# Projecting the next chunk's keys and queries halfway through the attention's up tiles, and normalising rows in two halves

## The edit

The keys and queries of the next chunk are projected after the fourth of the eight up tiles. The sums of squares come after the eighth, and scaling, exponentials and the running sum of the weights run at the end of the same turn. v is projected last. The second norm works in two halves of two tiles of 128 rows each, with signals of their own; so do the transposes of its rows. The high and low halves of the sums, so far in `y_hi` and `y_lo`, lie in `sum_hi` and `sum_lo`, which take the same room as `vsb` and `bnorm`. Routing steps, GpSimd's powers and scatters move to other places.

```diff
-FILLS = ["x", "stat", *SHARED_UP, "D0", "D1", *FRONT_UP, "b", "W0", "W1", "k", "q", "v"]
+FRONT_A = 4
+FILLS = ["x", *SHARED_UP, "D0", "D1", *FRONT_UP[:FRONT_A], "b", "k", "q", *FRONT_UP[FRONT_A:], "stat", "W0", "W1", "v"]
...
-        vsb = sb("vsb", [P, KD, CHUNK], F32, dense)
+        with ExitStack() as early:
+            vsb = sb("vsb", [P, KD, CHUNK], F32, early)
+        sum_hi = sb("sum_hi", [P, KD, CHUNK], F32R, dense)
...
-        bnorm = sb("bnorm", [P, TT, D], F32, dense)
+        with ExitStack() as early:
+            bnorm = sb("bnorm", [P, TT, D], F32, early)
+        sum_lo = sb("sum_lo", [P, KD, CHUNK], F32R, dense)
... TensorE
-            def turn_columns(turn, event, rows):
+            def turn_columns(turn, event, rows, ready):
                 s = bank_pair(turn, event)
-                for k in range(KD):
-                    for t in range(TT):
-                        mm = pe.transpose(...)
+                for w in range(2):
+                    pe.wait_ge(*ready[w])
+                    for k in range(KD):
+                        for t in range(2 * w, 2 * w + 2):
+                            mm = pe.transpose(...)
...
-                    pe.wait_ge(*norm2.before(turn, "xn2"))
-                    turn_columns(turn, "x", xn2)
-                if turn.front:
-                    (stat: four matmuls of ones_r with y_hi, y_lo)
+                    turn_columns(turn, "x", xn2, [norm2.before(turn, f"xn2_{w}") for w in range(2)])
...
-                    front_up(0, 1, 2, 3)
+                    front_up(0, 1)
                     if turn.shared:
                         counts()
-                    front_up(4, 5, 6, 7)
+                    front_up(*range(2, FRONT_A))
                 if turn.next:
-                    pe.wait_ge(*norm1.at(turn, "b"))
-                    turn_columns(turn, "b", bnorm)
+                    turn_columns(turn, "b", bnorm, [norm1.at(turn, "b")] * 2)
+                    pe.wait_ge(*pair_done.at(turn, "b"))
+                    for n, part in ((1, "k"), (0, "q")):
+                        proj(turn, part, (QKV0 + n * D, QKV0 + n * D + P), 3 * D, feat_hi, feat_lo)
+                if turn.front:
+                    front_up(*range(FRONT_A, FT))
+                if turn.next:
+                    (stat: four matmuls of ones_r with sum_hi, sum_lo)
                 if turn.front:
                     down(turn, (("W0", 0),), WO0, FRONT_UP, late=1)
                     down(turn, (("W1", 2),), WO0, FRONT_UP, late=1)
                 if turn.next:
-                    pe.wait_ge(*pair_done.at(turn, "b"))
-                    for n, part in ((1, "k"), (0, "q"), (2, "v")):
-                        proj(...)
+                    proj(turn, "v", (QKV0 + 2 * D, QKV0 + 2 * D + P), 3 * D, feat_hi, feat_lo)
... ScalarE, the new order of a turn
+                    hidden(turn, FRONT_UP[:FRONT_A], between)
+                    turned(turn, "b")
+                    square("k", kvsum)
+                    take("k", ksb)
+                    square("q", wsum)
+                    take("q", qsb)
+                    upper_sum("k", kvsum)
+                    upper_sum("q", wsum)
+                    hidden(turn, FRONT_UP[FRONT_A:], between, log_table)
+                    (Ln of both sums, Exp of both, Exp of k, Exp of -q: these stood at the turn's start)
+                    nc.scalar.activation(log_one[:, :], eps_c[:, 0:1], ACT.Silu)
                     take("v", vsb)
... VectorE
+                def result(w):
+                    dve.wait_ge(*pair_full.at(turn, f"W{w}"))
+                    V.tensor_tensor(x1[:, 2 * w:2 * w + 2, :], res[:, 2 * w:2 * w + 2, :],
+                                    ring[:, slot_of(turn, f"W{w}"), :, 0:D], ALU.add)...
+                    (bn_stats, bn_aggr, tensor_scalar for tiles 2w and 2w+1)
+                def rows_normed(w):
+                    dve.wait_ge(*pows.at(turn, ("n2a", "n2b")[w]))
+                    (xn2 for tiles 2w and 2w+1)
...
+                    (d, wv; scans of kvsum; attention(0); attention(1): the products of the
+                     shared tiles stand between them)
...
+                if turn.front and turn.next:
+                    first_norm(turn, 1)
+                if turn.front and turn.shared:
+                    route_select(turn)
                 if turn.front:
-                    for f in range(FT):
+                    for f in range(FRONT_A):
                         product(turn, f"S{f}")
+                        if f == 0 and turn.next:
+                            first_norm(turn, 2)
                         (ROUTING[f])
...
-            ROUTING = [(route_select,), (route_rank,), (), (), (route_slots,), (route_odds,), (route_shares,)]
+            ROUTING = [(route_rank,), (), (route_slots,), (route_odds,)]
...
                 if turn.next:
                     split_lo(turn, "b")
+                if turn.front and turn.shared:
+                    route_shares(turn)
                 if turn.next:
                     square_sum("k", kvsum)
                     square_sum("q", wsum)
                     lower_sum("k", kvsum)
                     lower_sum("q", wsum)
+                if turn.front:
+                    for f in range(FRONT_A, FT):
+                        product(turn, f"S{f}")
+                if turn.next:
+                    (ksb and qsb times rms)
+                if turn.front:
+                    result(0)
...
+                if turn.next:
+                    scans(wsum, ksb, wend, "wsum", early_rows)      # early_rows: rows_normed(0)
+                else:
+                    early_rows()
+                if turn.front:
+                    result(1)
+                    rows_normed(1)
... GpSimd
+                    power_a, power_b ahead of the eight lower halves; scatters 0 and 1 after the sixth
+                    and seventh, 2 to 5 ahead of the power of the first half, 6 to 8 ahead of that of
+                    the second
```

More of the change, by code:

```diff
@@ L272, in build @@
         norm1 = Signal(sem("norm1"), (), (), ["stats", "aggr", "ve", "u0", "u1", "ue", "scale", "b"])
[L273 to L276, removed]
+        norm2 = Signal(sem("norm2"), [f"{e}{w}" for w in range(2) for e in ("stats", "aggr", "ve", "xn2_")])
+        mid = Signal(sem("mid"), ["d", "wv", "kvsum", "kvend", "rec0", "y0", "rec1", "y1", "ylo0", "ylo1"],
+                     (), ["ksum", "qsum", "klo", "qlo", "kr", "qr", "wsum", "wend"])
         routed = Signal(sem("routed"), (), ["lg", "top", "less", "gt", "eq", "cgt", "need", "ceq", "ok", "tie", "sel", "selb",
@@ L797, in between @@
                         upper_expert(n)
-                    if turn.front and turn.shared and n == 1:
+                    if turn.front and turn.shared and n == ST + 1:
                         odds_tanh()
@@ L807, in copy_rows @@
                     act.wait_ge(id_out, scattered({"steady": turn.t, "tail": CHUNKS - 2, "last": CHUNKS - 1}[turn.kind]))
-                    act.wait_ge(*norm2.before(turn, "xn2"))
+                    act.wait_ge(*norm2.before(turn, "xn2_1"))
                     nc.scalar.copy(xrow[:, :, 0:D], xn2[:, :, :]).then_inc(*logit_out.did(turn, "row"))
@@ L846, in half_tanh @@
                                          ACT.Tanh, scale=0.5).then_inc(*logit_out.did(turn, "tanh"))
-                if turn.front:
+                if turn.shared:
+                    act.wait_ge(*pair_full.at(turn, SHARED_UP[0]))
+                    nc.scalar.copy(lgt[:, :], ring[LOGITS:LOGITS + RW, slot_of(turn, SHARED_UP[0]), 0, :]).then_inc(*logit_out.did(turn, "logit"))
+                    if not turn.front:
+                        half_tanh()
+                        copy_rows()
+                        odds_tanh()
@@ new lines, in turn_ @@
+                if turn.kind == "first":
+                    residual(*range(TT))
+                if turn.shared:
+                    hidden(turn, SHARED_UP, among_shared if turn.front else between)
+                if turn.front:
+                    for k in range(KD):
+                        act.wait_ge(*mid.at(turn, f"y{k}"))
+                        nc.scalar.copy(y_hi[:, k, :], kvsum[:, k, :]).then_inc(*rms_done.did(turn, f"yhi{k}"))
+                if turn.shared:
+                    for d in range(2):
+                        gated(d)
@@ new lines, in turn_, with take, square, upper_sum @@
+                if turn.front:
+                    hidden(turn, FRONT_UP[:FRONT_A], between)
+                if turn.next:
+                    turned(turn, "b")
+                    def take(part, to):
+                        act.wait_ge(*pair_full.at(turn, part))
+                        nc.scalar.copy(to[:, :, :], ring[:, slot_of(turn, part), :, :]).then_inc(*act_done.did(turn, part))
+                    def square(part, to):
+                        act.wait_ge(*pair_full.at(turn, part))
```

(160 more changed lines are left out.)

68 lines of the change are left out of this document (19 added, 49 removed).

## The program it belongs to

```python
def _L0_attn_ref(x, w_qkv, w_swiglu, w_out):
    qkv = _rms(x) @ w_qkv.T
    q, k, v = jnp.split(qkv, 3, axis=-1)
    q = _rms(q)
    k = _rms(k)
    w = jnp.exp(k)
    kv_cum = jnp.cumsum(w * v, axis=1)
    w_cum = jnp.cumsum(w, axis=1)
    y = jax.nn.sigmoid(q) * (kv_cum / (w_cum + 1e-06))
    uv = y @ w_swiglu.T                      # 256 -> 2 x 1024
    u, g = jnp.split(uv, 2, axis=-1)
    return x + u * jax.nn.silu(g) @ w_out.T
...
# ffn: router softmax and top 4 of 16; shared = silu_mul(x @ shared_gate_up.T) @ shared_down.T * sigmoid(...)
#      plus the sum over experts of silu_mul(x @ w_gu.T) @ w_d.T * weight
...
x = x + _L0_attn_ref(_layernorm(x), ...)
x = x + _L0_ffn_ref(_layernorm(x), ...)
```

## Where the time went without the edit

| what | value |
|---|---|
| median of 3 runs | 1082.33 us (1079.1 to 1084.7) |
| the profiled execution | 1081.48 us, span 1079.7 us |
| TensorE busy | 901.0 us (83% of the span) |
| VectorE, ScalarE, GpSimd busy | 745.0, 513.1, 559.3 us |
| one steady turn (`xn2` rows at 257.12 and again at 335.86 us) | 78.7 us |
| gate of a tile on ScalarE (silu), mean of 112 | 0.60 us |
| a pair of scans of 256 columns on VectorE | 1.39 us |
| the slots of the routing on VectorE (`route_slots`), 312.70 to 316.47 us | 3.8 us |
| the odds of the routing on VectorE (`route_odds`), 316.98 to 319.24 us | 2.3 us |

### Its profile

One profiled execution on the slowest core, in us unless ns is written; L12 is line 12 of the kernel. 1 busy time (PEld: TensorE's weight loads), 2 busy tenths in 40 slices (PEclk: granted clock), 3 DMA queues, 4 the chain that ended last, 5 costly groups with the idle time before them and its releaser, 6 DMA issues.

```text
span 1079.7 us, 20677 instructions
## 1 busy us (share of the span) xinstructions
PE 901.0 (83%) x5376; PEld 797.4 (74%) x5377; DVE 745.0 (69%) x1794; ACT 513.1 (48%) x1079; POOL 559.3 (52%) x455
## 2 busy tenths in 40 slices
PE   3189899899899899899899895639999999999920
PEld 2068778688688688787787784529989999989920
DVE  4764975975975966876867746857776767767722
ACT  4455535535545445346337322545555556556510
POOL 3041337337346356356366263826776767767740
PEclk9699999999999999999999998859999999999975
DMA  6004912003003102102102015666877877878769
GB/s 257 20 1 139 338 46 102 25 19 107 26 13 107 39 5 101 39 16 90 39 27 80 20 39 219 227 242 115 137 137 124 129 121 128 139 124 132 115 140 366
DMA packets 78480, 115.78 MB, mean 107 GB/s; under 512 B 8784, under 2 KB 66256, under 8 KB 78064
## 3 DMA queue, kind: packets, MB, share of 16 engines
q1 hardware_dynamic: 50368, 73.28, 21.1%
q0 software_dynamic: 26928, 37.90, 19.8%
q10 hardware_dynamic: 1152, 4.19, 1.0%
HBM read 59.51 MB, written 65.27 MB: 116 GB/s over the span
## 4 chain that ended last, share of the span: by engine, by line
PE 51%; issue 15%; DVE 14%; DMA 8%; POOL 6%; ACT 5%; SPq 1%; DVEq 1%; POOLq 0%; ACTq 0%
PE ring L507 37%; PE scr L507 4%; POOL listed L1476 3%; POOL hid_lo L1422 2%; DVE kvsum L1230 2%; PE ring L666 2%; DMA sum_a<-ysb,put_now 2%; DMA part<-sum_b 2%; DVE ksb L1256 2%; DVE ksb L1253 2%; DMA sum_b<-ysb,put_now 2%; PE ring L683 1%; PE scr L698 1%; DVE hid L1034 1%; PE scr L699 1%
## 5 line engine op out<-in xcount | busy, mean ns | idle before, releaser
L1422 POOL TENSOR_TENSOR hid_lo<-hid,hid_hi 128x512 fp32r<-128x512 f32 x112 | 158.4, 1419 | 210.1 <-ACT hid_hi L768 209.7
L1476 POOL DMA_INDIRECT listed<-xrow,slot_u x128 | 140.9, 1101 | 38.9 <-issue 38.8
L1488 POOL DMA_INDIRECT sum_a<-ysb,put_now x72 | 112.2, 1559 | 80.1 <-ACT ysb L928 48.2
L507 PE MATMUL ring<-y_hi,whi 128*128 128x512 f32 x256 | 107.1, 418 | 53.2 <-DVE y_lo L1261 26.7
L507 PE MATMUL ring<-whi,hid_hi 128*128 128x256 f32 x448 | 129.1, 288 | 9.8 <-POOL hid_lo L1422 8.2
L507 PE MATMUL ring<-feat_hi,whi 128*128 128x512 f32 x288 | 118.2, 410 | 12.1 <-DVE feat_lo L983 4.8
L507 PE MATMUL ring<-wlo,hid_hi 128*128 128x256 f32 x448 | 126.9, 283 | 0.0
L507 PE MATMUL ring<-whi,hid_lo 128*128 128x256 f32 x448 | 126.9, 283 | 0.0
L1488 POOL DMA_INDIRECT sum_b<-ysb,put_now x72 | 112.0, 1555 | 27.8 <-DMA sum_b<-ysb,put_now 15.6
L775 ACT ACTIVATE gate<-ring 128x512 f32<-128x512 f32 x112 | 65.9, 595 | 120.6 <-PE ring L507 119.9
L507 PE MATMUL ring<-feat_lo,whi 128*128 128x512 f32 x288 | 114.4, 397 | 0.0
(11 more groups left out here) (207 smaller groups left out, 2335.1 us busy)
## 6 DMA issues: line engine op xcount, KB each, us to landing
xg<-listed SPq DMA_DIRECT2D x144, 144.0 KB, 2.3
eraw<-w_rows SPq DMA_DIRECT2D x16, 608.0 KB, 9.7
w_rows<-w_up SPq DMA_DIRECT2D x1, 5632.0 KB, 22.4
xin<-x SPq DMA_DIRECT2D x8, 512.0 KB, 3.5
sum_b<-x SPq DMA_DIRECT2D x8, 512.0 KB, 3.0
sum_a<-xn SPq DMA_DIRECT2D x8, 512.0 KB, 2.9
part<-sum_a SPq DMA_DIRECT2D x8, 512.0 KB, 12.2
part<-sum_b SPq DMA_DIRECT2D x8, 512.0 KB, 13.9
```

What stands on the lines that cost most here:

```text
L507: mm = pe.matmul(out, lhs[a], rhs[b], start=first and n == 0, stop=last and n == 2)
L1422: G.tensor_tensor(hid_lo[:, f, :], hid[:, silu.events[turn.kind].index(event) % 2, :], hid_hi[:, f, :].bitcast(F32), ALU.subtract).then_in ...
L1476: G.indirect_dma_start(out=listed, out_offset=bass.IndirectOffsetOnAxis(ap=slot_u[:, i:i + 1], axis=0), in_=xrow[:, i % TT, :], in_offset= ...
L1488: G.indirect_dma_start(out=sums[j % SUMS], out_offset=bass.IndirectOffsetOnAxis(ap=put_now[:, at:at + 1], axis=0), in_=ysb[:, j, :], in_of ...
```

## Expected

TensorE was taken to set the pace of the dense phase. Six steady turns at +4.5 us (+27), less 3.8 us in the tail turn and about 2 us at the edges, gave net +21: 1103 us, range 1084 to 1120.

## Timing with the edit

The edit cost 3.8% of the run time.

The changed kernel takes 1122.78 us (median of 4 runs, 1121.49 to 1129.45) against 1082.38 us before: a ratio of 1.0383, with a 95% interval of 1.0339 to 1.0427. It is slower by about 41 us (3.83% of the kernel before; the medians differ by 40.4 us). The direction was forecast (1103 us); the time lies above the forecast range of 1084 to 1120 us.

A forecast was written before the change was run, and what follows sets the result against it.

The forecast's parts named there:

- six equal steady turns, and edges worth -2 us: Whole launch: each of six steady turns 4.5 us longer, +27 us together; launch edges about 2 us shorter.
- v gain time at the first chain: Launch edges: v overlaps the first chain, part of the about 2 us the edges were to gain.
- The wait for `y_lo` vanishes, 3.8 us a turn: TensorE's largest gap: VectorE reaches `y` some 5 us sooner, saving 3.8 us in each of seven turns.
- A wait of at least 3.3 us, taken as 5 us, at `b`: After the transposes of `b`: TensorE stands at least 3.3 us without the down products; 5 us taken, for routing steps on VectorE.
- bare wait: At `b`: 3.5 us from last product to `feat_lo`, plus 0.7 us gate, less 1.0 us transposes, given as 3.3 us.
- A gap of 4 us at the normalised rows: Before the normalised rows' transposes: only v, 2.7 us, still covers the chain; a 4 us gap against 0.7 us before.
- the scans of the weights ahead of the second half: On VectorE at the normalised rows: wsum scans precede the second half and give back the 0.8 us saved by halving.
- early first rows would gain little: At the normalised rows: halving them saves 0.8 us, which the wsum scans give back.
- A steady turn 4.5 us longer: Sum per steady turn: -3.8 for `y_lo`, +5 at `b`, +4 at the rows, -0.7 for the old gap there.
- The tail turn, -3.8 us: The tail turn gains 3.8 us, the vanished wait for `y_lo`.

## Afterwards

### Why the prediction was wrong

The direction was right, and the time was not. Forecast: 1103 us (1084 to 1120); measured: 1122.8 us, a ratio of 1.0383 to the kernel before. Each kernel was measured beside the kernel before, so a gain below is the difference of two such ratios, with 1% taken as 10.8 us.

**The main cause, outright.** TensorE sets the pace of the dense phase, and the change took away work that had filled its waits. Two places carry most of the loss. First, the projections of k and q now follow the transposes of `b` directly, and TensorE stands 4.4 to 4.6 us in every steady turn (7.1 us in the first turn) until the low half of `b` is ready. With one up tile of 2.7 us put between them this wait fell to 1.9 us and the kernel took 1106.8 us, 19.7 us less. Second, once per launch, a load of input comes too late: it is issued behind the copies of the expert weights, and these behind a store that the change made 15 us later (110.7 against 95.4 us). VectorE stood 17.9 us for it and TensorE 15.5 us. With the copies issued early in the first turn the kernel took 1110.7 us, 14.6 us less. With both edits it took 1090.0 us, 0.6% over the kernel before: 34.8 of 41.5 us are back.

**The step that failed: six equal steady turns, and edges worth -2 us.** The prediction charged every steady turn 4.5 us, let only those six turns pay for the two new waits, and took the rest of the launch as 2 us shorter. Between marks in the traces the profiled spans (48.0 us apart, where about 21 were forecast) say otherwise:

- The first steady turn is 21.6 us longer, not 4.5, because of the late load. The prediction followed no DMA queue. In the kernel before VectorE already waited 3.4 us for this load, so a store that moves by 15 us with everything queued behind it had to be followed down that queue. With the copies early the kernel before gained 5.4 us as well, so about 9 of the 14.6 us, give or take 5, are of the change's making.
- The stretch up to the first turn's mark is 11.6 us longer. The first turn also projects k and q behind `b` and also norms its rows, so it has both new waits, 7.1 us and 3.5 us, which the sum left out. Nor did v gain time at the first chain: the sums of squares wait 3.4 us for their low half, where v and q had covered them, and the first up tile starts 2.0 us later. The tile put ahead of k brought this turn's wait from 7.1 to 2.6 us; no run isolated its other parts.
- From the last turn's mark to the end the span is 4.6 us longer; that stays unexplained.

The first steady turn is thus 17.1 us, and the start and the end together 18.2 us, worse than forecast; the five other steady turns are 3.1 us and the tail turn 5.4 us better.

**The wait for `y_lo` vanishes, 3.8 us a turn: right.** It is gone in all seven turns.

**A wait of at least 3.3 us, taken as 5 us, at `b`: right in the steady turns.** It is 4.6 us. (The terms of the bare wait, 3.5 + 0.7 - 1.0, give 3.2.) Routing steps on VectorE add only 0.5 and 0.7 us; the rest is the chain gate, product, high halves, low half.

**A gap of 4 us at the normalised rows: right in size, half right in cause.** It is 2.2 us for the second half and 1.5 us for its split. The prediction blamed the scans of the weights ahead of the second half. With half of the scans moved behind it the wait was still 1.8 us, because GpSimd's power, behind a scatter, came next, and the kernel took 1130.5 us. That early first rows would gain little was right: with the four tiles normalised together the kernel took 1121.7 us, the same within the interval.

**A steady turn 4.5 us longer: right for five of the six.** They are 3.9 us longer. The waits named give -3.8 + 4.6 + 2.2 + 1.5 us, less 0.4 us for the old split and 0.9 us of a wait for `hid_lo` that went too: 3.2 us. The other 0.7 us, for which the prediction had no term, are busy time: in these five turns TensorE is busy 371.7 us, against 368.2 us before, with as many matmuls, at a mean granted clock of 0.95 against 0.97.

**The tail turn, -3.8 us: undersized.** It is 9.2 us shorter: besides `y_lo`, the last wait for rows fell from 5.4 to 3.4 us, and one of 0.9 us for `hid_lo` went. The other 2.6 us were not isolated.

**Queue order.** In the trace the late load took 13.8 us from issue to landing, and the median of the eight is 3.5 us. The copy issued just before it landed at 155.8 us, the load at 157.1 us. The Trainium skill, page "DMA: Bandwidth & Descriptors", section "Queues, rings and completion order", says that each DMA engine takes the descriptors of one queue in ring order. The trace agrees: a load issued behind a backlog on the same queue lands late. It doesn't separate this order from the bandwidth that the copies take at the same time.

### What to carry to other kernels

When work moves to another place in a full engine's order, price both ends: what it hides where it goes, and what it used to hide where it was. Here k and q had covered the chain to the next turn's rows, and the down products the chain behind `b`. A transpose whose halves two other engines must make needs that chain's length in other work behind it: put independent tiles there. One tile of 2.7 us took 2.7 us off the wait.

Follow also what hangs on a moved store or signal in a DMA queue. A one-off backlog is invisible in the steady turns; here it made the first of them 21.6 us longer, about as much as the other five together (19.4 us). And count every turn that has a new wait, the first one too: its start was 11.6 us slower.

Splitting the rows in two gained nothing here, because the second half ended the wait. Ask this first, and then whether the helper engine (here GpSimd with its scatters) is free when it is needed.

### What the runs showed of the hardware

After TensorE's wait of 4.6 us its next matmuls ran nearly all at the lower level. Stretches of the changed kernel: us, busy time of each engine, then the granted clock, DMA share and GB/s.

```profile
254.80:260.40 5.60, 1.05 (x9) 0.79 (x7) 5.26 (x11) 2.63 (x4) 2.53 (x2) 0.77 0.00 0
260.40:265.00 4.60, 4.53 (x11) 3.63 (x12) 0.72 (x5) 0.00 (x0) 0.00 (x0) 0.53 0.00 0
265.00:291.00 26.00, 26.00 (x160) 23.40 (x160) 10.80 (x19) 17.92 (x25) 13.05 (x11) 1.00 0.09 34
296.90:303.50 6.60, 5.09 (x17) 3.99 (x18) 4.94 (x6) 0.00 (x0) 5.11 (x5) 0.74 0.35 124
```

A granted clock of 0.53 is nearly all at 1.2 GHz of 2.4; in these 4.6 us TensorE did 11 matmuls, which start 0.43 us apart at that level and 0.23 us apart at the full clock. So a wait of 4.6 us cost about 2 us more, an estimate from 11 starts that are 0.20 us further apart. The kernel before paid nearly as much behind its wait of 3.8 us for `y_lo`:

```profile
295.30:299.30 4.00, 3.86 (x11) 3.08 (x12) 3.03 (x18) 0.03 (x1) 1.04 (x1) 0.61 0.38 131
```

The change has two such places in a turn where there was one. Over five steady turns the granted clock is 0.95 instead of 0.97, and TensorE is busy 0.7 us longer in each.

The Trainium skill, page "TensorE: Matmul & The Clock Gate", section "Loop structure matters more than you think", has VectorE's copy of a result out of PSUM as a thing that doesn't break the warm state, where the next matmuls follow at once. Here they could not follow at once, since they read what VectorE and ScalarE had to make, and after 4.6 us without a matmul the clock was 0.53. The trace doesn't contradict the page: its condition, that the next matmuls follow, was not met here.

Unexpected was also how long an issue can take. In the changed kernel the first weight copy, of 5632 KB, took SyncE 0.97 us to issue, and the third, of 640 KB, 16.9 us. The load of `xin` took it 6.4 us behind the copies, and 0.4 us with the copies issued early. So the same issue holds SyncE longer when copies are queued ahead of it; the delay lies in the issuing engine too, and not only in the data.
